# Attention of 16 batches in groups of four: q and k products of 448 columns, single buffers, and another order in the first group

## The diff under test

Two groups of two batches share one set of q and k products, so that each product streams 448 columns: q and k are made in eight steps (four of q, four of k), then the two groups follow each other. The new keys of the second group are kept in a new fp32 tile, which GpSimd splits. The probabilities, their transposed halves and the raw FFN weights go from two buffers to one. In the first set q stays at 224 columns for each group, 40 matmuls with no use for their result stand around the first transposes, the second group's rows land in another tile and are loaded and normalised before the first k product, wq and wk come in contiguous halves, and GpSimd does two of the splits of wq. Loops are written out, and some semaphores are merged. Three of the twelve rounded FFN chunks move into the projection. The core of the diff:

```diff
+WARM = (32, 8)
...
-        wbuf = sb("ffn_raw", [P, 2, F], fp32)
+        wbuf = sb("ffn_raw", [P, F], fp32)
...
-        xT = [sb(f"xT_{s}", [P, DC, 2 * TQ], f32r, half1) for s in ("hi", "lo")]
-        qT = [sb(f"qT_{s}", [P, DC, 2 * TQ], f32r, half1) for s in ("hi", "lo")]
+        xT = [sb(f"xT_{s}", [P, DC, 4 * TQ], f32r, half1) for s in ("hi", "lo")]
+        qT = [sb(f"qT_{s}", [P, DC, 4 * TQ], f32r, half1) for s in ("hi", "lo")]
+        kN = sb("k_new", [P, DC, 2 * TQ], fp32, half1)
         xb = sb("xb", [TQ, 2, D], fp32, half1)
-        prob = sb("prob", [TQ, 2, PPAD], fp32, half1)
-        pT = [sb(f"pT_{s}", [CK, 2, 4 * TQ], f32r, half1) for s in ("hi", "lo")]
+        prob = sb("prob", [TQ, PPAD], fp32, half1)
+        pT = [sb(f"pT_{s}", [CK, 4 * TQ], f32r, half1) for s in ("hi", "lo")]
...
-        PW = [(0, slice(0, D // 2)), (0, slice(D // 2, D)), (1, slice(0, D)), (2, slice(0, D))]
+        EARLY, LATE, ALL = slice(0, D // 2), slice(D // 2, D), slice(0, D)
+        PW = [(0, EARLY), (0, LATE), (1, EARLY), (1, LATE), (2, ALL)]
...
+            load_x(0, 0)
+            load_x(0, 1)
+            for n in range(2):
+                eng.dma_start(raw(n), wqT[n, :, :, :]).then_inc(pw_in[n], 16)
+            load_x(1, 0)
+            load_x(1, 1)
+            for n in range(2, 4):
+                eng.dma_start(raw(n), wkT[n - 2, :, :, :]).then_inc(pw_in[n], 16)
             eng.dma_start(gin[0:1, 0:1], g_xattn.rearrange("(a b) -> a b", a=1)).then_inc(g_in, 16)
             eng.dma_start(gin[0:1, 1:2], g_ffn.rearrange("(a b) -> a b", a=1)).then_inc(g_in, 16)
-            eng.dma_start(wraw[:, 1, :, :], wkT).then_inc(pw_in[2], 16)
             load_k(0, 0)
-            eng.dma_start(wraw[:, 2, :, :], wvT).then_inc(pw_in[3], 16)
+            eng.dma_start(raw(4), wvT).then_inc(pw_in[4], 16)
+            load_x(2, 0)
+            load_x(2, 1)
             load_v(0, 0)
-            load_x(1, 0)
-            load_x(1, 1)
+            load_w(0)
             load_k(0, 1)
-            group(0, (0, 0), first=True)
-            with eng.Fori(1, 3) as g:
-                group(g, (4 * g, 2 * g))
-            group(3)
-            with eng.Fori(4, 6) as g:
-                group(g, (4 * g - 16, 2 * g - 2))
-            group(6, (8, 10), more=False)
+            load_w(1)
+            load_v(0, 1)
+            load_w(2)
...
                 eng.tensor_tensor(kT[LO][:, u, :, 0:KC], kraw[:, :, :], fr(kT[HI][:, u, :, 0:KC]), ALU.subtract).then_inc(k_split[u], 1)
-                eng.wait_ge(pw_lo, len(PW))
+                if g % 2 == 1:
+                    fresh = kN[:, :, u * TQ:(u + 1) * TQ]
+                    eng.wait_ge(kn_in, 2 * g + 2)
+                    eng.tensor_scalar(kT[HI][:, u, :, KC:KEYS], fresh, 1.0, 0.0, ALU.mult, ALU.add).then_inc(kn_hi, 1)
+                    eng.wait_ge(kn_hi, g + u)
+                    eng.tensor_tensor(kT[LO][:, u, :, KC:KEYS], fresh, fr(kT[HI][:, u, :, KC:KEYS]), ALU.subtract).then_inc(kn_ok[u], 1)
...
+            eng.wait_ge(pw_in[0], 16)
+            eng.tensor_scalar(wsp[0][HI][:, :, EARLY], raw(0), 1.0, 0.0, ALU.mult, ALU.add).then_inc(wq0_hi, 1)
+            eng.wait_ge(wq1_hi, 1)
+            eng.tensor_tensor(wsp[0][LO][:, :, LATE], raw(1), fr(wsp[0][HI][:, :, LATE]), ALU.subtract).then_inc(wq1_lo, 1)
...
+                    nc.scalar.copy(kN[:, j - 4, :], bank[:, 2 * TQ:4 * TQ]).then_inc(kn_in, 1)
+                    nc.scalar.copy(kT[HI][:, :, j - 4, KC:KEYS],
+                                   bank[:, 0:2 * TQ].rearrange("p (u t) -> p u t", u=2)).then_inc(qk_hi[j % 2], 1)
...
             def exp(g, u):
                 act.wait_ge(bias_ok[u], g + 1)
-                act.wait_ge(pt_mm[u], g)
-                nc.scalar.activation(prob[:, u, 0:KEYS], S_BANK[u][0:TQ, 0:KEYS], ACT.Exp, bias=expbias[:, u:u + 1],
+                if g + u > 0:
+                    act.wait_ge(pt_mm[1 - u], g + u)
+                nc.scalar.activation(prob[:, 0:KEYS], S_BANK[u][0:TQ, 0:KEYS], ACT.Exp, bias=expbias[:, u:u + 1],
                                      scale=SCALE, accum_out=rowsum[:, u:u + 1]).then_inc(exp_ok[u], 1)
 
             def pt(g, u):
                 act.wait_ge(pt_mm[u], g + 1)
-                act.wait_ge(av_mm[u], g)
-                nc.scalar.copy(pT[HI][:, u, :], PT_BANK[0:CK, 0:4 * TQ]).then_inc(pt_hi[u], 1)
+                if g + u > 0:
+                    act.wait_ge(av_mm[1 - u], g + u)
+                nc.scalar.copy(pT[HI][:, :], PT_BANK[0:CK, 0:4 * TQ]).then_inc(pt_hi[u], 1)
...
             first_half_over(act)
             oT_high(1, 1)
             oT_high(2, 0)
+            round_w(9)
             oT_high(2, 1)
             deviations(0, 4)
+            sign_w(9)
             oT_high(3, 0)
             oT_high(3, 1)
             act.wait_ge(nmean2_ok, 1)
             center(0, 0)
             center(0, 1)
-            with act.Fori(4, 6) as i:
-                oT_high(i, 0)
-                oT_high(i, 1)
+            oT_high(4, 0)
+            round_w(10)
+            oT_high(4, 1)
+            sign_w(10)
+            oT_high(5, 0)
             center(1, 0)
+            oT_high(5, 1)
             center(1, 1)
+            round_w(11)
+            sign_w(11)
...
+            def keep_clock(n):
+                for _ in range(n):
+                    nc.tensor.matmul(AV_BANK[:, 0:P], identb[:, :], identb[:, :], start=True, stop=True)
+
+            def first_q(i, e):
+                o = 2 * i + e
+                dst = Q_BANK[i][:, e * 2 * TQ:(e + 1) * 2 * TQ]
+                for n, (a, b) in enumerate(((HI, HI), (HI, LO), (LO, HI))):
+                    if e == 0:
+                        if n == 0:
+                            pe.wait_ge((wq0_hi, wq1_hi)[i], 1)
+                            for s in xT_hi:
+                                pe.wait_ge(s, 1)
+                        elif n == 1:
+                            for s in xT_lo:
+                                pe.wait_ge(s, 1)
+                        else:
+                            pe.wait_ge((pw_lo, wq1_lo)[i], 1)
+                    for c in range(DC):
+                        ins = nc.tensor.matmul(dst, wsp[0][a][:, c, o * P:(o + 1) * P], xT[b][:, c, 0:2 * TQ],
+                                               start=(n == 0 and c == 0), stop=(n == 2 and c == DC - 1))
+                if e == 1:
+                    ins.then_inc(qk_mm[i], 1)
+
+            def second_q(i):
+                for s in xT_lo:
+                    pe.wait_ge(s, 2)
+                pe.wait_ge(qk_lo[i], 1)
+                for e in range(2):
+                    o = 2 * i + e
+                    ins = products(Q_BANK[i][:, e * 2 * TQ:(e + 1) * 2 * TQ],
+                                   [(wsp[0][a][:, c, o * P:(o + 1) * P], xT[b][:, c, 2 * TQ:4 * TQ])
+                                    for c in range(DC) for a, b in PASSES])
+                ins.then_inc(qk_mm[i], 1)
+
+            def qk(s, j):
+                for n in xT_lo:
+                    pe.wait_ge(n, 2 * s + 2)
+                pe.wait_ge(qk_lo[j % 2], 4 * s + j // 2)
+                if j >= 6:
+                    pe.wait_ge(kn_in, 4 * s + j - 5)
+                elif j < 2:
+                    pe.wait_ge(kn_in, 4 * s - 1 + j)
+                if s == 0:
+                    pe.wait_ge(pw_lo, 2 if j < 6 else 3)
+                w, e = wsp[j // 4], j % 4
+                products(Q_BANK[j % 2][:, 0:4 * TQ], [(w[a][:, c, e * P:(e + 1) * P], xT[b][:, c, :])
+                                                      for c in range(DC) for a, b in PASSES]).then_inc(qk_mm[j % 2], 1)
...
             def scores(g, u):
-                for s in qk_lo:
-                    pe.wait_ge(s, 2 * g + 2)
+                if g % 2 == 0:
+                    for s in qk_lo:
+                        pe.wait_ge(s, 2 * g + 4)
+                else:
+                    pe.wait_ge(kn_ok[u], g // 2 + 1)
                 pe.wait_ge(k_split[u], g + 1)
-                pe.wait_ge(exp_ok[u], g)
-                products(S_BANK[u][0:TQ, 0:KPAD], [(qT[a][:, c, u * TQ:(u + 1) * TQ], kT[b][:, u, c, :])
+                if g > 0:
...
+            def even(s):
+                g = 2 * s
                 v(g, 0)
                 scores(g, 0)
                 v(g, 1)
                 transpose_p(g, 0)
                 scores(g, 1)
-                if last:
-                    transpose_o(0, 0)
-                else:
-                    transpose_x(g + 1, 0)
-                    transpose_x(g + 1, 1)
-                if first:
+                if s < SUPER - 1:
+                    transpose_x(g + 2, 0)
+                    transpose_x(g + 2, 1)
+                if s == 0:
                     pe.wait_ge(gates_ok, 1)
+                if s == 2:
+                    pe.wait_ge(wmean_ok, 1)
                 values(g, 0)
                 transpose_p(g, 1)
-                if last:
+                v(g + 1, 0)
+                values(g, 1)
+
+            def odd(s):
```

(261 more changed lines are left out.)

497 lines of the change are left out of this document (263 added, 234 removed).

## What the kernel has to compute

```python
def _L0_xattn_ref(x, mask, k_cache, v_cache, wq, wk, wv, wo):   # x: 16 x 112 x 512, caches: 16 x 375 x 512
    q = jnp.einsum('bsd,ed->bse', x, wq)
    k_new = jnp.einsum('bsd,ed->bse', x, wk)
    v_new = jnp.einsum('bsd,ed->bse', x, wv)
    k = jnp.concatenate([k_cache, k_new], axis=1)
    v = jnp.concatenate([v_cache, v_new], axis=1)
    scores = jnp.einsum('bqd,bkd->bqk', q, k) * scale
    attn = jax.nn.softmax(scores, axis=-1)
    out = jnp.einsum('bqk,bkd->bqd', attn, v)
    return jnp.einsum('bqd,ed->bqe', out, wo)
def bitlinear(x, w):                          # 8-bit rows times ternary weights
    return jnp.einsum('bsd,hd->bsh', act_quant(x), weight_quant(w))
h = jax.nn.silu(bitlinear(x, w1)) * bitlinear(x, w3)      # hidden width 1408
x = x + jnp.tanh(g_xattn[0]) * _L0_xattn_ref(_layernorm(x), mask, ctx, ctx, wq, wk, wv, wo)
x = x + jnp.tanh(g_ffn[0]) * _L0_ffn_ref(_layernorm(x), w1, w2, w3)
```

## Baseline

| | value |
|---|---|
| time, median of three runs | 405.23 us |
| profiled execution | 404.11 us, span 402.3 us, mean granted clock 0.999 |
| PE busy | 382.0 us (95%) |
| DVE, ACT, POOL busy | 238.9, 193.8, 195.7 us |
| q and k products, 128x224 | 768 matmuls in six groups of 128 |
| stretch 0.00 to 16.00 us | PE busy 8.38 us, granted clock 1.00 |
| stretch 16.00 to 32.00 us | PE busy 16.00 us, granted clock 1.00 |
| stretch 32.00 to 48.00 us | PE busy 13.90 us, granted clock 1.00 |
| stretch 48.00 to 240.00 us | PE busy 191.70 us |
| chain of waits | PE 67%, DVE 16%, issue 9% |

### One profiled run, no edit

How to read it: one execution, slowest core, us unless ns; L and a number is a source line. 1 busy time by engine, 2 the same in 40 slices (tenths; PEclk the granted TensorE clock), 3 DMA queues, 4 the chain that set the end, 5 groups by cost and what they waited for, 6 DMA issues and landing times.

```text
span 402.3 us, 6676 instructions
## 1 busy us (share of the span) xinstructions
PE 382.0 (95%) x2192; PEld 288.8 (72%) x2201; DVE 238.9 (59%) x480; ACT 193.8 (48%) x286; POOL 195.7 (49%) x134
## 2 busy tenths in 40 slices
PE   2997999999999999999999999999987999999985
PEld 2985988988988888978978978888743444444432
DVE  5568568267145235334343153677877989999684
ACT  4433243244243577687787333232147465563631
POOL 1679784955865855865856800002205344352310
PEclk9999999999999999999999999999999999999999
DMA  7858798695535656956943624555102455445352
GB/s 245 314 191 304 253 369 279 183 346 173 137 143 191 220 207 200 308 188 227 340 169 100 222 93 144 156 201 186 25 15 55 103 93 111 114 93 119 89 120 82
DMA packets 46359, 71.49 MB, mean 178 GB/s; under 512 B 28804, under 2 KB 29828, under 8 KB 45956
## 3 DMA queue, kind: packets, MB, share of 16 engines
q1 hardware_dynamic: 46340, 71.25, 55.6%
HBM read 57.38 MB, written 7.34 MB: 161 GB/s over the span
## 4 chain that ended last, share of the span: by engine, by line
PE 67%; DVE 16%; issue 9%; ACT 4%; DMA 2%; DVEq 1%; POOLq 0%; SPq 0%; ACTq 0%
PE bank L917 62%; DVE hid L800 5%; DVE hamax L807 2%; ACT hid L574 2%; PE bank L957 1%; PE bank L974 1%; DVE yb L837 1%; PE bank L924 1%; ACT hid L563 1%; DVE xamax L788 1%; DMA wraw<-wqT 1%; DVE xb L635 1%; DVE hclip L811 1%; PE bank L1054 1%; DMA ot<-o_dram 1%
## 5 line engine op out<-in xcount | busy, mean ns | idle before, releaser
L917 PE MATMUL bank<-ffn_ternary,xqT 128*128 128x512 bf16 (+1 forms) x329 | 68.3, 361 | 3.4 <-DVE hid L800 3.1
L917 PEld LDWEIGHTS bank<-ffn_ternary,xqT 128*128 128x128 bf16 x336 | 32.7, 98 | 38.5 <-issue 4.0
L369 POOL TENSOR_TENSOR v_lo<-vraw,v_hi 125x1536 fp32r<-125x1536 f32 x16 | 56.3, 3516 | 1.3
L392 POOL TENSOR_SCALAR hq<-hid 128x768 bf16<-128x768 f32 (+1 forms) x27 | 20.8, 782 | 66.7 <-ACT hid L574 66.7
L362 POOL TENSOR_TENSOR kT_lo<-kraw,kT_hi 128x1500 fp32r<-128x1500 f32 x16 | 50.2, 3139 | 1.3
L574 ACT ACTIVATE hid<-hid,magic,hmul 128x768 f32<-128x768 f32 (+1 forms) x27 | 24.9, 969 | 44.1 <-DVE hmul L815 44.1
L367 POOL TENSOR_SCALAR v_hi<-vraw 125x1536 fp32r<-125x1536 f32 x16 | 23.7, 1484 | 38.6 <-PE bank L917 29.2
L360 POOL TENSOR_SCALAR kT_hi<-kraw 128x1500 fp32r<-128x1500 f32 x16 | 25.3, 1579 | 31.8 <-PE bank L917 17.7
L917 PE MATMUL bank<-xT_hi,wq_hi 128*128 128x224 f32 x128 | 37.1, 290 | 1.2 <-DVE xT_lo L641 1.2
L1054 PE MATMUL bank<-ffn_ternary,hqT 128*128 128x512 bf16 x152 | 35.2, 379 | 2.0 <-issue 2.0
L381 POOL TENSOR_SCALAR xc<-xc,xmul 128x512 f32<-128x512 f32 x14 | 9.7, 696 | 55.4 <-DVE xmul L794 55.4
(11 more groups left out here) (125 smaller groups left out, 955.9 us busy)
## 6 DMA issues: line engine op xcount, KB each, us to landing
ffn_raw<-wffn SPq DMA_DIRECT2D x24, 704.0 KB, 5.8
vraw<-ctx SPq DMA_DIRECT2D x16, 768.0 KB, 5.1
kraw<-ctxT SPq DMA_DIRECT2D x16, 750.0 KB, 5.5
xb<-x SPq DMA_DIRECT2D x16, 224.0 KB, 5.2
o_dram<-ob SPq DMA_DIRECT2D x16, 224.0 KB, 5.4
ot<-o_dram SPq DMA_DIRECT2D x14, 256.0 KB, 2.8
x<-x SPq DMA_DIRECT2D x7, 512.0 KB, 3.8
out<-yb SPq DMA_DIRECT2D x14, 256.0 KB, 2.2
```

The costliest lines, as they stand in the source:

```text
L369: eng.tensor_tensor(vv[LO][0:CK, u, 0:3, :], vraw[0:CK, :, :], fr(vv[HI][0:CK, u, 0:3, :]), ALU.subtract).then_inc(v_split[u], 1)
L392: eng.tensor_scalar(hq[:, u, a], hid[:, u, a], -MAGIC, 1.0, ALU.add, ALU.mult).then_inc(hq_ok[u], 1)
L917: ins = nc.tensor.matmul(dst, a, b, start=(n == 0), stop=(n == len(pairs) - 1))
```

## On the chip

New time over old: 1.009, so slower.

The kernel became slower: 408.68 us, the median of five runs (408.5 to 409.66), against 405.45 us before (403.99 to 406.71). The ratio is 1.009 with a 95% interval of 1.0071 to 1.0109. The forecast was 395.3 us (390 to 401). The ratio is taken from the runs and not from the two medians, which are 0.8% apart. All ratios here leave out runs more than 1.5% above the fastest of the same kernel; medians and ranges do not.

The account below looks back on a forecast made before the run. TensorE was taken to bound the first half, busy almost without a gap from 48 to 240 us. From 405.2 us, gains of 11.2 us and costs of 1.3 us gave about 395.3 us, range 390 to 401 us.

Parts of the forecast that it names:

- products of 448 columns save 6.8 us: q and k products: 672 become 336, each about 0.203 us against 0.224 us for two of 224, saving about 6.8 us.
- the start gives back 2.5 and 1.9 us: At the start, extra matmuls bring the faster pace forward, 2.5 us; earlier normalising ends the second group's row wait, 1.92 us.
- the forecast 11.2 us: Total gain claimed in the first half: 6.8 us from wider products, 2.5 us from early pace, 1.92 us from a wait.
- that, single buffers, and rounding moved into the projection may cost 1 to 2 us: Cost set against the gain: GpSimd's key splits during the first group, single buffers and rounding in the projection, 1 to 2 us.
- the 1.92 us wait: At the start, TensorE's wait for the second group's rows, claimed to go as these are normalised before the first k product.
- The strongest way to the other side: GpSimd's key-split chain: four odd groups each wait 3 us and the early pace stays slow; gain gone, about 408 us.
- a chance of 0.08: Chance given to a time within 1% of before, beside 0.87 for faster and 0.05 for slower by over 1%.

Follow-up runs that it names:

- all edits: Changed kernel with row maximum before normalisation, normalisation after the sixth q and k product, and last raw weight chunk loaded and rounded behind the last attention rows: 396.42 us, ratio 0.978.

## Afterwards

### Why the prediction was wrong

**The outcome.** The kernel got 0.9% slower, 408.68 us against 405.45 us, where 395.3 us was forecast. The main cause is the place that the change gives to VectorE's normalisation of the next rows. It stands ahead of work that TensorE waits for, and there it meets GpSimd, whose instruction holds it: in four of the five places where that cost time a subtraction of 3.1 or 3.5 us, in the fifth a copy and a subtraction of 1.2 us. A pair of these normalisations takes 1.0 us alone and took 3.64 us beside such a subtraction. In the attention half this cost 12.9 us in the first of the changed kernel's two traces: 9.6 us in the second groups of the first three sets (waits for exp, and score products at half pace behind two of the waits) and 3.3 us between q and k products. Three runs show it. Without GpSimd's long subtractions, VectorE's order unchanged, the kernel took 396.7 us, with 2.0 us of waits for exp left. With the order on VectorE mended in both places and the last weight load moved it took 396.4 us. With the row maximum alone put ahead of the normalisation TensorE's wait for exp went from 5.7 to 0.4 us, and the median to 404.7 us. So the forecast's 395.3 us was nearly reached once this one order was mended.

**Right: products of 448 columns save 6.8 us.** They ran 0.2038 us apart, two of 224 columns 0.2233 us; times 336 that is 6.6 us. PE busy did not move by this, as matmuls overlap; the distance of starts did.

**Right in the first trace, but not in every one: the start gives back 2.5 and 1.9 us.** The prediction had the 40 extra matmuls bring the faster pace forward (2.5 us) and the earlier loading end a wait of 1.9 us for the second group's rows. The first q products ran at the full pace from 9.2 us on, and the wait went. Both groups' q and k products were done at 32.07 us. Before, the same work lay in 23.65 us to the first v product, 10.79 us for the second group's products and 3.05 us for its transposes with their wait, together 37.49 us. Of the difference of 5.4 us, 0.9 us is the pace of 48 pairs of k products, which leaves 4.5 us. That the extra matmuls did it was not tried. They do not always: in the second trace of the same kernel some 24 q products ran 0.21 us apart and the same work was done at 33.73 us, 1.7 us later, and in the trace without GpSimd's long subtractions the granted clock was 0.50 from 9.5 to 12.8 us. In the other four edited kernels' traces the pace was full.

So 11.1 us of the forecast 11.2 us came in the first trace, and 12.9 us went in the same half: 243.94 - 11.1 + 12.9 is 245.7 us, the start of the projection in that trace.

**Wrong: the step "that, single buffers, and rounding moved into the projection may cost 1 to 2 us".** This term was counted from GpSimd's splits and from when the new keys would be ready, and the cost measured about 15 us: 12.9 us in the attention half and 2.4 us in the projection. The keys were not the trouble. TensorE waited for them at most 0.7 us once the order was mended; that they were ready 1 us before their scores in the changed kernel says less, as those scores were themselves 1.1 to 2.4 us late. What failed is that no term stood for GpSimd's work holding VectorE's: the new place of the normalisation was put at nothing. The old profile had the hint: before the change, the pair in front of the 1.92 us wait took 4.27 us beside a GpSimd subtraction, and the mean over all such instructions was 858 ns against 540 ns at the start. That wait was read as rows arriving late.

The Trainium skill, "SBUF — State Buffer", section "SBUF: two separate sides", says that GpSimd shares a pair of ports with VectorE under an exclusive lock, which VectorE takes in a two-port mode or with two SBUF inputs against a GpSimd instruction that reads SBUF, and that whoever starts first keeps it for the whole instruction while the other is blocked. The trace agrees. The normalisation at 55.93 us, begun after GpSimd's subtraction, ended 0.3 us after it, 2931 ns after its own start; the one at 143.62 us, begun 0.8 us after a subtraction of 3.5 us, ended 0.3 us after that too. A proportionally lower rate would not tie both ends to GpSimd's. The order decides: in five traces VectorE's split of wk (1.22 us alone) began 0.02 to 0.08 us before GpSimd's first key subtraction, kept its 1.2 us, and GpSimd took 4.13 to 4.19 us in place of 3.1; in the second trace of the changed kernel GpSimd began first, kept 3.12 us, and the split took 2.74 us. The sums over the raw FFN weights, with one SBUF input, took 1.61 us beside the same work.

**The strongest way to the other side came out at the right time by the wrong mechanism.** It said that each of four odd groups would wait 3 us for GpSimd's keys, that the early pace would stay slow, and that the time would be about 408 us. The waits came in three of the odd groups and the time was 408.7 us, but GpSimd was not late; it blocked VectorE, part of the loss stood between q and k products, and in the first trace the early pace was full. That the number agrees is luck. With the keys' chain unchanged and only VectorE's order mended, the waits went. The outcome, a ratio of 1.009, lies within 1%, to which a chance of 0.08 was given; that was too low for an order in which four engines' new timings had to fit.

**The half pace was left out.** Behind waits of 2.4 and 2.2 us TensorE fell to half pace, the first time at a granted clock of 0.51 over 3.3 us, and 12 score products took 4.28 and 4.20 us instead of 2.72: 3.0 us of the 9.6. In the four traces that keep both the order and GpSimd's subtractions, all seven waits for exp of 2.1 to 2.4 us were followed by such a fall, the one of 1.8 us and the four of 1.1 us by none; but a wait of 2.3 us before a k product was followed by none either, and one of 3.0 us there by one. In the changed kernel's first five runs the mean granted clock was 0.983 to 0.992, in the runs with all edits 0.999 to 1.000. The mean alone does not say what was lost: in the FFN the clock fell once in three of the edited kernels' traces, and the time from the first FFN product to the end was 110.6 us there as in the first trace without such a fall. The Trainium skill, "TensorE: Matmul & The Clock Gate", section "Part 1: The HAM clock gate", ties the clock to how busy TensorE has been of late; the traces agree in so far as the falls of the attention half stand behind idle time, as the 0.51 behind 2.4 us.

**The projection took 2.4 us more in the first trace.** One part is a new wait of 1.6 us: with a single raw weight buffer the last weight load stood in the queue until 277.04 us, when the chunk before it had been rounded, and the loads of the last rows stood behind it. With that load moved the stretch took 48.54 us in place of 50.33, but in four other traces with the load unmoved it took 48.58 to 49.20 us, with waits of at most 0.7 us on these rows. What the load costs stays open between 0.0 and 1.8 us; before the change the stretch took 47.95 us.

### What to carry to other kernels

When a change moves a VectorE instruction, look whether this form is held by GpSimd: compare its shortest and longest run in the old trace, and see whether the longest ends with a GpSimd instruction. Here the normalisation (SBUF to SBUF) was held, and sums and row statistics, which read SBUF as well, were not. Keep a form that is held behind the instructions that TensorE waits for. A pace gained on the limiting engine is kept only if each handover still fits in the shorter gap: count the chain from the last score product to exp in the new order, with the blocked length and not the mean. If single buffers put a load behind a wait in an in-order queue, the loads behind it wait as well. And trace the same kernel twice before a difference of 1 to 2 us is put down to an edit: the start and the projection moved by as much here without one.

### What the runs showed of the hardware

- Two normalisations of 112x512 fp32 on VectorE took 1.0 us alone, 1.24 to 1.36 us where they met only the end of a GpSimd subtraction in the kernel before, and 1.8 to 4.4 us beside more of GpSimd's work. Reductions and subtractions that read PSUM kept their lengths beside the same work (row maximum 0.65 to 0.67 us), and so did sums (1.61 us) and row statistics (0.66 to 0.70 us) that read SBUF.
- Of a VectorE and a GpSimd instruction that hold each other, the one that began first kept its length and the other paid: 4.13 to 4.19 us for a GpSimd subtraction of 3.1 us, or 2.74 us for a VectorE split of 1.22 us.
- Idle stretches of TensorE of 2.4 and 2.2 us were each followed by products at half pace, while one of 2.3 us and one of 1.1 us in the same trace were not.
- The runs lay wider apart where waits were left: the ten runs of the kernel with only the row maximum moved between 400.2 and 408.0 us, the four of the one with all three edits between 395.5 and 396.6 us.
